# Row sums of the attention by a transposing sum and one short product, reciprocals spread by DMA

**Profiler page.** The page is one execution under the profiler, slowest core; times in us unless marked ns, Lnnn a source line. Parts: engine busy times, 40 slices in busy tenths (PEclk is TensorE's granted clock), DMA queues, the critical chain, the costliest instruction groups (busy, mean ns, idle before and its releaser), DMA issues. The chain is left out here.

```text
span 2835.5 us, 47837 instructions
## 1 busy us (share of the span) xinstructions
PE 2747.5 (97%) x15020; PEld 2256.8 (80%) x15020; DVE 2163.0 (76%) x3483; ACT 2035.1 (72%) x3947; POOL 2344.4 (83%) x2323
## 2 busy tenths in 40 slices
PE   7899999999999999999999999999999999999966
PEld 5777888777878888888888888888888888888744
DVE  5578888778878778887877877777777777777745
ACT  3577777777767777777777777777777777777841
POOL 4299999888888788878888888888889888988970
PEclk9999999999999999999999999999999999999985
DMA  6755665555555544455454544545434454443112
GB/s 233 252 183 201 201 212 186 187 200 169 184 176 187 175 150 174 155 178 187 163 167 165 177 157 167 193 159 179 149 135 173 148 171 156 142 156 103 63 44 71
DMA packets 150235, 469.74 MB, mean 166 GB/s; under 512 B 15578, under 2 KB 26332, under 8 KB 149985
## 3 DMA queue, kind: packets, MB, share of 16 engines
q1 hardware_dynamic: 148232, 464.85, 48.2%
q10 hardware_dynamic: 1752, 1.84, 0.2%
HBM read 386.81 MB, written 79.82 MB: 165 GB/s over the span
## 5 line engine op out<-in xcount | busy, mean ns | idle before, releaser
L780 POOL TENSOR_TENSOR acc<-acc,scores 128x512 f32<-128x512 f32 (+1 forms) x832 | 1104.6, 1328 | 42.9 <-ACT scores L1144 14.5
L762 POOL TENSOR_TENSOR P_lo<-scores,P_hi 128x512 fp32r<-128x512 f32 x672 | 883.4, 1315 | 223.6 <-ACT scores L1144 222.6
L1467 DVE SCALAR_TENSOR_TENSOR running_max<-S_ps,rk,running_max 128x512 f32<-128x512 f32 (+1 forms) x896 | 668.5, 746 | 248.5 <-ACT scores L1130 246.3
L1451 DVE TENSOR_TENSOR scores<-scores,Mb_ps 128x512 f32<-128x512 f32 (+1 forms) x960 | 648.3, 676 | 153.7 <-PE Mb_ps L1001 153.7
L1130 ACT ACTIVATE scores<-S_ps,rk 128x512 f32<-128x512 f32 (+1 forms) x960 | 650.9, 678 | 136.6 <-PE S_ps L847 121.8
L1144 ACT ACTIVATE scores<-scores 128x512 f32<-128x512 f32 (+1 forms) x960 | 596.2, 621 | 73.8 <-DVE scores L1451 71.2
L1143 ACT ACTIVATE P_hi<-scores 128x512 fp32r<-128x512 f32 x672 | 422.9, 629 | 277.2 <-DVE scores L1451 177.6
L845 PE MATMUL S_ps<-QT_hi,KT_hi 128*128 128x512 f32 (+1 forms) x960 | 496.1, 517 | 7.5 <-DVE running_max L1467 5.3
L845 PE MATMUL K_ps<-Wkv_hi,kvT 128*128 128x256 f32 (+1 forms) x1664 | 470.8, 283 | 2.4 <-DVE kvT L1524 2.4
L847 PE MATMUL K_ps<-Wkv_hi,kvT 128*128 128x256 f32 (+1 forms) x1664 | 470.9, 283 | 0.0
L846 PE MATMUL K_ps<-Wkv_lo,kvT 128*128 128x256 f32 (+1 forms) x1664 | 470.2, 283 | 0.0
(11 more groups left out here) (230 smaller groups left out, 4678.9 us busy)
## 6 DMA issues: line engine op xcount, KB each, us to landing
kvT<-kvT_scratch SPq DMA_DIRECT2D x403, 512.0 KB, 3.7
Wq_hi<-weight_halves_scratch SPq DMA_DIRECT2D x48, 512.0 KB, 5.6
Wq_lo<-weight_halves_scratch SPq DMA_DIRECT2D x48, 512.0 KB, 6.4
Wo_hi<-weight_halves_scratch SPq DMA_DIRECT2D x48, 512.0 KB, 4.2
Wo_lo<-weight_halves_scratch SPq DMA_DIRECT2D x48, 512.0 KB, 5.6
kvT_scratch<-built SPq DMA_DIRECT2D x45, 512.0 KB, 3.7
xrow<-in_ctx SPq DMA_DIRECT2D x48, 256.0 KB
Wkv_hi<-weight_halves_scratch SPq DMA_DIRECT2D x24, 512.0 KB, 5.7
```

The costliest lines, as they stand in the source:

```text
L762: e.tensor_tensor(P_lo[n % PB][0:r, :], prob(t)[0:r, :], f(P_hi[n % PB][0:r, :]), ALU.subtract)\
L780: e.tensor_tensor(a[0:r, :], a[0:r, :], prob(t)[0:r, :], ALU.add).then_inc(s_acc, 1)
L1451: e.tensor_tensor(d, d, Mb_ps[0:r, :], ALU.add).then_inc(s_d, 1)
L1467: e.scalar_tensor_tensor(a, src, k, a, ALU.mult, ALU.max).then_inc(s_top, 1)
```

**Old kernel.**

| what | before |
|---|---|
| time, median of three runs (range) | 2839.02 us (2838.04 to 2840.0) |
| the profiled execution: its time, and its span | 2837.39 us, 2835.5 us |
| PE busy (share of the span) | 2747.5 us (97%) |
| DVE, ACT, POOL busy | 2163.0, 2035.1, 2344.4 us (76, 72, 83%) |
| 1300 to 1600 us: PE, DVE, ACT, POOL busy | 300.00, 239.81, 226.62, 257.33 us, granted clock 1.00 |
| 2200 to 2500 us: PE, DVE, ACT, POOL busy | 300.00, 233.63, 232.68, 263.66 us, granted clock 1.00 |
| PE turns of the row sums (L1008), of the reciprocals (L1015) | 256 each, 38.8 and 38.3 us busy |

**Reference program.**

```python
q = rms_norm(heads(latents @ Wq), q_norm_w)      # 32 heads
k = rms_norm(heads(concat(context, latents) @ Wk), k_norm_w)   # 8 heads
v = heads(concat(context, latents) @ Wv)
scores = einsum('bhgqd,bhkd->bhgqk', q, k) / sqrt(128)
probs = softmax(scores, axis=-1)                 # exp(s - max) / row sum
out = einsum('bhgqk,bhkd->bhgqd', probs, v)
return out.reshape(b, 256, 32 * 128) @ Wo
```

**Modification.** The row sums of a half group are made in two parts. DVE sums `acc` by a reduction with `apply_transpose`, in blocks of 32x32, which leaves 128x16 partial sums; one product on PE with a 128x32 matrix of ones and zeros (`same`) adds the four partition blocks and gives the sums as 16x32. DVE takes the reciprocals there; a DMA stores them in DRAM, and a second one loads them spread over 128 partitions into `rb_all`. DVE multiplies `OT_n` by it six steps after the product. To make room in SBUF, the keys' tiles lose their padding and the second `xrow` buffer goes: for the first batch's odd tiles its place is taken by the scores' first row, later tiles share one buffer. The raw bias moves to `running_max`.

```diff
@@ fill(s): the order of PE's side jobs; AT = row sums, RB = reciprocals, O = output product
             10: [("AT", 2 * v - 3)],
             11: [("O", 2 * v - 4, 0)],
             13: [("O", 2 * v - 4, 1)],
-            15: [("RB", 2 * v - 3), ("QT", v, 0)],
+            15: [("QT", v, 0)],
...
             21: [("O", 2 * v - 3, 0)],
             23: [("O", 2 * v - 3, 1)],
             25: [("AT", 2 * v - 2), ("KT", v, 2)],
-            27: [("RB", 2 * v - 2), ("QT", v, 1)],
+            27: [("QT", v, 1)],
...
+    def divided(s):
+        return [x[1] for x in fill(s - 6) if x[0] == "AT"]
@@ tiles
-        KT_hi = sb("KT_hi", [P, NKP], F32R)
-        KT_lo = sb("KT_lo", [P, NKP], F32R)
+        KT_hi = sb("KT_hi", [P, NK + 1], F32R)
+        KT_lo = sb("KT_lo", [P, NK + 1], F32R)
-        a_braw = ring[0:1, 0, :]
+        a_braw = top[0:1, :]
-        xrow = [sb(f"xrow{i}", [P, E]) for i in range(2)]
+        xrow = sb("xrow", [P, E])
-        sums = sb("sums", [P, 2, 4])
-        rinv = sb("rinv", [P, 2, 4])
+        sums = sb("block_sums", [P, 2, 16])
+        same = sb("same_in_block", [P, 32])
+        rrow = sb("rrow", [16, 32])
+        rb_all = sb("rinv_spread", [P, QW])
+        def xrow_of(k):
+            return row[0] if k < CTX and k % 2 else xrow[:]
@@ sync (DMA queue)
+                if b:
+                    e.wait_ge(s_ff, F_AT["X", *TILES[k - 1]] + 1)
-                e.dma_start(xrow[k % 2][0:rows, :], src).then_inc(s_xr[k % 2], 16)
+                e.dma_start(xrow_of(k)[0:rows, :], src).then_inc(s_xr[k % 2], 16)
+            def store_reciprocals(p):
+                e.wait_ge(s_fr, F_AT["AT", p] + 1)
+                e.dma_start(rsd[p % 2].rearrange("(i q) -> i q", q=32), rrow[:]).then_inc(s_rd, 16)
+            def spread_reciprocals(p):
+                e.wait_ge(s_rd, 16 * (p + 1))
+                if p:
+                    e.wait_ge(s_dv, p)
+                e.dma_start(rb_all[:], rsd[p % 2:p % 2 + 1, :].to_broadcast([P, QW])).then_inc(s_rb, 16)
...
+                for x in fill(s - 1):
+                    if x[0] == "AT":
+                        store_reciprocals(x[1])
+                for x in fill(s - 3):
+                    if x[0] == "AT":
+                        spread_reciprocals(x[1])
@@ tensor
-            def turn_sums(p):
-                e.wait_ge(s_acc, acc_no(NJ * p + NJ - 1))
+            def add_blocks(p):
+                if p == 0:
+                    e.wait_ge(s_same, 1)
+                e.wait_ge(s_bs, p + 1)
                 out = take(("AT", p))
-                for i in range(4):
-                    ins = e.transpose(out[:, i * P:(i + 1) * P], acc[p % 2][:, i * P:(i + 1) * P], ident[:])
-                ins.then_inc(s_ff, 1)
-
-            def spread_reciprocal(p):
-                e.wait_ge(s_ri, p + 1)
-                out = take(("RB", p))
-                for i in range(4):
-                    ins = e.transpose(out[:, i * P:(i + 1) * P], rinv[:, p % 2, i:i + 1].to_broadcast([P, P]), ident[:])
-                ins.then_inc(s_ff, 1)
+                e.matmul(out[0:16, 0:32], sums[:, p % 2, :], same[:], start=True, stop=True).then_inc(s_ff, 1)
@@ vector
+            e.reduce_sum(same[:], ident[:].rearrange("p (i a) -> p a i", a=32), AX.X).then_inc(s_same, 1)
...
                 elif job[0] == "AT":
                     p = job[1]
-                    e.reduce_sum(sums[:, p % 2, :], out.rearrange("p (i k) -> p i k", k=P), AX.X).then_inc(s_fr, 1)
-                    e.wait_ge(s_fr, F_AT[job] + 1)
-                    e.reciprocal(rinv[:, p % 2, :], sums[:, p % 2, :]).then_inc(s_ri, 1)
-                elif job[0] == "RB":
-                    p = job[1]
-                    e.wait_ge(s_ot, p + 1)
-                    e.tensor_tensor(OT_n[:], OT_n[:], out, ALU.mult).then_inc(s_fr, 1)
+                    if p:
+                        e.wait_ge(s_rd, 16 * p)
+                    e.reciprocal(rrow[:], out[0:16, 0:32]).then_inc(s_fr, 1)
+            def sum_blocks(p):
+                e.wait_ge(s_acc, acc_no(NJ * p + NJ - 1))
+                if p >= 2:
+                    e.wait_ge(s_ff, F_AT["AT", p - 2] + 1)
+                e.tensor_reduce(sums[:, p % 2, :], acc[p % 2][:].rearrange("p (j a) -> p j a", a=32), AX.X, ALU.add,
+                                apply_transpose=True).then_inc(s_bs, 1)
+            def divide(p):
+                e.wait_ge(s_rb, 16 * (p + 1))
+                e.wait_ge(s_ot, p + 1)
+                e.tensor_tensor(OT_n[:], OT_n[:], rb_all[:], ALU.mult).then_inc(s_dv, 1)
...
-                for x in fill(s - 2):
-                    if x[0] == "RB":
-                        OT_low(x[1])
+                for x in fill(s + 1):
+                    if x[0] == "AT":
+                        sum_blocks(x[1])
+                for p in divided(s - 2):
+                    OT_low(p)
+                for p in divided(s):
+                    divide(p)
```

More of the change, by code:

```diff
@@ L158, in real @@
                 return job[1] < B and job[2] < NJ
-            return 0 <= job[1] < (HALVES if job[0] in ("RB", "O", "MT", "AT") else UNITS)
+            return 0 <= job[1] < (HALVES if job[0] in ("O", "MT", "AT") else UNITS)
         return [x for x in jobs if real(x)]
+    def divided(s):
+        return [x[1] for x in fill(s - 6) if x[0] == "AT"]
     def splits(s):
@@ L294, in attention @@
         kvd = nc.dram_tensor("kvT_scratch", [B, NJ, P, 2 * E], F32, kind="Internal").ap()
+        rsd = nc.dram_tensor("rinv_scratch", [2, QW], F32, kind="Internal").ap()
         qkvd = nc.dram_tensor("self_qkv_scratch", [SELF, P, 3 * DG], F32, kind="Internal").ap()
-        KT_hi = sb("KT_hi", [P, NKP], F32R)
-        KT_lo = sb("KT_lo", [P, NKP], F32R)
+        KT_hi = sb("KT_hi", [P, NK + 1], F32R)
+        KT_lo = sb("KT_lo", [P, NK + 1], F32R)
         V_hi = [sb(f"V_hi{i}", [P, max(map(len, HALF)), HD], F32R) for i in range(2)]
@@ L449, in attention @@
         s_mb = sem("negated_max_spread")
-        s_ri = sem("row_reciprocal")
+        s_same = sem("same_in_block")
+        s_bs = sem("block_sums")
+        s_rd = sem("row_reciprocals_stored")
+        s_rb = sem("row_reciprocals_spread")
+        s_dv = sem("OT_divided")
         s_rs = sem("row_sums")
@@ L773, in add @@
                     if p >= 2:
-                        e.wait_ge(s_ff, F_AT["AT", p - 2] + 1)
+                        e.wait_ge(s_bs, p - 1)
                     e.tensor_tensor(a[:], prob(t - 1)[:], prob(t)[:], ALU.add).then_inc(s_acc, 1)
@@ L944, in build @@
                     e.wait_ge(s_xr[k % 2], 16 * (k // 2 + 1))
-                    src = xrow[k % 2][:]
+                    src = xrow_of(k)
                 out = take(("X", b, n))
@@ L1054, in _ @@
                     elif x[0] == "AT":
-                        turn_sums(x[1])
-                    elif x[0] == "RB":
-                        spread_reciprocal(x[1])
+                        add_blocks(x[1])
                     else:
@@ L1153, in OT_high @@
             def OT_high(p):
-                e.wait_ge(s_fr, F_AT["RB", p] + 1)
+                e.wait_ge(s_dv, p + 1)
                 if p:
@@ L1299, in _ @@
                     squares(what)
-                for x in fill(s - 1):
-                    if x[0] == "RB":
-                        OT_high(x[1])
+                for p in divided(s - 1):
+                    OT_high(p)
                 for chunk in splits(s):
@@ L1318, in _ @@
             e.wait_ge(s_pad, 5)
+            e.wait_ge(s_id, 2)
+            e.reduce_sum(same[:], ident[:].rearrange("p (i a) -> p a i", a=32), AX.X).then_inc(s_same, 1)
             e.wait_ge(sa_w, 32)
```

**Predicted.** The prediction took TensorE (PE) to bound the kernel: 46 to 56 us of turns less 6 to 13 us for the product, 3 us for POOL and 4 us for transfers leave 34 us, giving 2804 us, between 2790 and 2823 us.

**Effect.** The edit hardly moved the run time (-0.28%).

The kernel after takes 2830.94 us in the median (2828.86 to 2833.44, 8 runs), the kernel before 2838.56 us (8 runs) beside it: a ratio of 0.9972, with a 95% interval of 0.9962 to 0.9983. That is 7.6 us faster, where 34 to 35 us were forecast.

What follows compares the result with a forecast made beforehand.

Steps and rivals of the forecast that it cites:

- 3 us are lost to POOL: Late in the kernel a faster PE meets POOL's low halves more often, which takes back 3 us.
- forecast 33 to 50: PE's stream gets 33 to 50 us shorter, middle 41, once the new product is charged against the removed turns.
- Turns are worth 46 to 56 us of PE's stream: In 64 half groups, 128 groups of four turns go, each worth 0.36 to 0.44 us: 46 to 56 us.
- The product costs at most 0.1 to 0.2 us: PE's new 32-column product in each half group costs at most 0.1 to 0.2 us, 6 to 13 us in all.
- The multiplication may grow by some tenths of a microsecond: DVE's multiplication of OT_n, with both operands in SBUF, may take some tenths of a microsecond longer.
- The others have slack: From 1300 to 2500 us PE is busy in every microsecond, and the other engines have slack.
- The transfers of the reciprocals are hidden, but for 4 us at the end: The two transfers between product and division are hidden, except in the last half group, where they add some 4 us.
- The transposing sum takes about as long as the old one: DVE's new sum of 128x512 fits before its idleness if it takes about the old one's 0.68 us.
- the rival with a sum of 3 us: DVE's transposing sum takes 3 us, each half group loses 1 us more than saved, ending near 2860 us; slower: chance 0.06.

**Why the prediction was right in its direction and wrong in its size.**

The prediction said: PE bounds the kernel, 128 groups of turns are worth 46 to 56 us, the small product costs 6 to 13 us, 3 us are lost to POOL and 4 us to the transfers at the end, and 34 us remain. Measured were 7.6 us (2838.56 to 2830.94 us, ratio 0.9972, 0.9962 to 0.9983). The main cause is that DVE was not slack everywhere: of the 33.1 us by which four steps of PE's stream got shorter in the trace, 17.3 us were given back in three others where PE waits for DVE or GpSimd, 16.9 us of them in the first half of the attention, which thus gained nothing at all (1326.5 to 1328.2 us, while the second half went from 1288.2 to 1276.0 us). Some 6 us of this come from the multiplication of DVE, whose second operand moved from PSUM to SBUF; a run shows it. That DVE holds PE up in the first half even with the cheap multiplication is read from the waits, and no run isolates it. The second cause is a small product that holds PE up for 0.33 us and not 0.1 to 0.2 (some 21 us of the stream and 16 us of the kernel's time, where 6 to 13 were forecast), so that 33.1 us is the lower end of the forecast 33 to 50. A third, likely and not shown in the kernel after, is the place of the tiles in SBUF.

- **Turns are worth 46 to 56 us of PE's stream: right.** With the small product left out as well, the four steps of a unit in which turns stood were 1.68 us shorter in the second half of the kernel (0.42, 0.41, 0.43 and 0.42 us), which is 54 us in 32 units. To read the price from the distance of starts and not from busy times (77 us) was sound.
- **The product costs at most 0.1 to 0.2 us: wrong, the term that was mis-sized.** Leaving it out made those steps 0.30 and 0.35 us shorter and the kernel 15.9 us faster (2824.20 to 2808.26 us). Its two instructions occupy 0.16 us to the next start; the rest is, in one of its two places in a unit, a scores' product ahead of it that waits 0.32 us for its successor and no longer 0.23, and turns behind it that take 0.41 us and no longer 0.36 (in the other place the two neighbours lose 0.09 and 0.10 us). The forecast priced it per column from four like turns in a row, but a single odd instruction in the stream pays for both of its borders. Four turns for the sums cost 0.43 us, so replacing them gained 0.1 us a half group. Nearly all that the change gained on PE came from the reciprocals' turns, which no PE work replaced. (The Trainium skill's page "TensorE: Matmul & The Clock Gate", section "Wait — 56ns, not 53.3ns?", has a floor of about 25 ns from start to start for matmuls however small. By that rule alone two of them would take some 0.05 us, an estimate from the page's figure; in the trace 0.04 us lie between the two starts, which agrees with the floor, and the borders around them are the larger part.)
- **The multiplication may grow by some tenths of a microsecond, off the path: the step that failed in kind.** It went from a mean of 675 ns to 1210 ns, with 2.2 us and more in places, because its second operand moved from PSUM to SBUF and GpSimd works on SBUF beside it: in 44 of 64 cases it took what GpSimd's running instruction had left and 0.55 us more. The halves of the scores that GpSimd (POOL) makes grew with it, from a mean of 1315 to 1355 ns; where the multiplication began first, it took 0.68 us and GpSimd's half 1.80 us in place of 1.30. The warning stood in the kernel before: DVE's split of the same tile, with both operands in SBUF, had a median of 1246 ns. With the operand taken from PSUM and all else as in the change, the kernel was 14.1 us faster than before in place of 7.6; the kernel before with only its operand moved to SBUF was 11.9 us slower. The longer instruction stands one instruction ahead of the running maximum that releases PE's next scores, and in the step behind it PE lost 0.78 us a unit early in the kernel, 0.23 us with the PSUM operand. (The Trainium skill's page "GPSIMD Engine Reference", section "1. Specifications", says that GpSimd's SBUF interfaces are shared with VectorE and that DVE instructions with two SBUF inputs contend for them. The traces agree: a mean of 1210 ns with two SBUF inputs, 677 ns with one.)
- **The others have slack: right in the mean, wrong in places, and the largest term put at nothing.** DVE is idle for 23% of the time and still has stretches with no idle time at all. The prediction read a stage late in the kernel and one idle gap of one half group and carried them to all 64 half groups. In the first half PE's waits for DVE rose from 6.2 to 15.8 us; with the cheap multiplication they were still 12.1 us, and the first half gained 4.5 us where the second gained 12.4. The first half has more side work for DVE (the later self attention, more values kept whole). That this work is what makes the difference was not tried.
- **3 us are lost to POOL: wrong engine.** PE's waits for POOL's halves stayed at 27.2 us (26.8 before).
- **The transfers of the reciprocals are hidden, but for 4 us at the end: the first part right, the second wrong.** Leaving them out changed nothing (2824.20 against 2823.25 us). At the end they hide behind PE's output products of the half group before, and the 3.3 us by which the stretch behind the last scores grew stayed without them (3.0 us). These products ran longer at the lower of the two levels of TensorE's clock: all twelve and not the first five started 0.42 us or more apart.
- **The transposing sum takes about as long as the old one: right**, 0.70 us against 0.68 us, so the rival with a sum of 3 us had no case. Its price does not add up either: 1 us lost in each of 64 half groups would be 64 us, near 2903 us, and not 2860.
- **Not foreseen: the tiles' addresses.** To make room, the change shortens two tiles of keys. That alone made the kernel before 6.4 us slower (ratio 1.0024, 1.0014 to 1.0034). In the kernel after, the steps that neither lost turns nor wait for DVE are 5.4 us longer in all, where the short tiles alone made the same steps 5.2 us longer. Yet declaring the key tiles last, which restored the place of the other tiles in the kernel after, gained nothing that can be told from zero (2828.69 us, 8.4 us below before), so its share in the missing time is likely but not shown.

Added up from the two traces: the four steps with turns got 33.1 us shorter (54 us for the turns, less 21 for the small product), the three steps that wait for DVE and POOL 17.3 us longer, all other steps 5.4 us longer, the stretch ahead of the first scores 1.4 us and that behind the last 3.3 us longer. That leaves 5.7 us between the two profiled executions, and 7.6 us between the medians. The two ends vary by 2 to 3 us from kernel to kernel, so their part is not to be put down to the change.

**What to carry to other kernels.**

When a spread operand is moved off TensorE, look where it lands: a DVE instruction that read one input from PSUM and now reads both from SBUF is dearer than the same shape suggests whenever GpSimd works on SBUF beside it, and so is GpSimd (here 1210 ns for 676, and 1.80 us for 1.30). Look in the trace before for an instruction of the same shape that already has both inputs in SBUF. Price a small product that stands alone between large ones by its two borders, not by its columns; removing work from PE pays only where nothing takes its place. And read slack at each place of the schedule, early and late, because an engine that is idle for a fifth of the time can still hold up single steps.

**What was not expected of the hardware.**

- The same multiplication of 128x512 fp32 took 676 ns with one operand in PSUM, and 676 to 5267 ns (mean 1210) with both in SBUF, in a kernel where GpSimd was busy 84% of the time. In 44 of 64 cases it took what was left of GpSimd's running instruction (0.19 to 2.21 us) and 0.55 us more; 14 times it began 0.02 to 0.03 us ahead of GpSimd, took 0.68 us, and GpSimd's instruction took 1.80 us in place of 1.30.
- The transposing sum of 128x512 to 128x16 in 32x32 blocks took 0.70 us, as much as a plain sum of the same input (0.68 us). A reciprocal of 16x32 took 335 ns, one of 128x4 178 ns.
- A product of 32 columns cost a dense stream of mostly 512-column products 0.30 to 0.35 us, three quarters of four turns of 128 columns each (0.43 us).
- Two tiles shortened from 1920 to 1858 columns, with no instruction changed, made 512-column products start 236 ns apart in place of 227 (the queries') and 233 in place of 229 (the scores'), and the kernel 0.24% slower. What in the addresses does it was not isolated.
